# One-hots of a two-feature unit made by compares of 256 columns instead of 512

### Which function is being tuned?

```python
e = jnp.stack([tbl_0[ids[:, 0]], tbl_1[ids[:, 1]], ..., tbl_31[ids[:, 31]]], axis=1)  # 2048 x 32 x 128
dot_products = jnp.einsum('bfd,bgd->bfg', e, e)
iu, ju = jnp.triu_indices(32, k=1)
z = dot_products[:, iu, ju]                          # 496 products a sample
h = jnp.concatenate([z, dense_ctx], axis=1)          # 512 inputs
h = jnp.maximum(h @ W_top1 + b_top1, 0.0)
h = jnp.maximum(h @ W_top2 + b_top2, 0.0)
y = h @ W_top3
```

### What does the change do?

Each compare over a unit's two features (2 x 256 columns) becomes two compares, one for each feature. The one-hots, the slots and the handoff after four steps of the loop stay.

```diff
                     for kk in range(K_HALF):
                         k = h * K_HALF + kk
-                        last_op = nc.vector.tensor_scalar(onehot[:, (2 * u + h) % HALF_SLOTS, kk, :, :].rearrange("p e s -> p (e s)"),
-                                                          id_rows[:, slot, :, :].rearrange("p e s -> p (e s)"),
-                                                          row_no[:, k:k + 1], None, ALU.is_equal)
+                        for e in range(2):
+                            last_op = nc.vector.tensor_scalar(onehot[:, (2 * u + h) % HALF_SLOTS, kk, e, :],
+                                                              id_rows[:, slot, e, :], row_no[:, k:k + 1], None,
+                                                              ALU.is_equal)
                     last_op.then_inc(onehot_ready, 1)
```

### What did one profiled run look like?

One profiled execution on the slowest core, in us unless ns is written; L12 is line 12 of the kernel. 1 busy time (PEld: TensorE's weight loads), 2 busy tenths in 40 slices (PEclk: granted clock), 3 DMA queues, 4 the chain that ended last, 5 costly groups with the idle time before them and its releaser, 6 DMA issues.

```text
span 465.0 us, 11092 instructions
## 1 busy us (share of the span) xinstructions
PE 401.2 (86%) x4564; PEld 373.2 (80%) x4564; DVE 261.3 (56%) x489; ACT 125.0 (27%) x220; POOL 336.4 (72%) x324
## 2 busy tenths in 40 slices
PE   0464679999989999899799989999899997899688
PEld 0464678998979898899779879898779887798577
DVE  2385569782857456962657454771858445560410
ACT  1324310322122321432123321332122320242123
POOL 5777777777877777777777777777777777777400
PEclk9997979999999999999899998999999998999889
DMA  7969964643245713242334414252224412232100
GB/s 134 239 155 213 181 216 84 96 94 87 61 85 84 101 53 90 72 105 61 73 73 90 96 51 90 56 108 73 71 76 89 97 51 77 69 69 52 41 3 0
DMA packets 31293, 42.08 MB, mean 91 GB/s; under 512 B 11077, under 2 KB 24141, under 8 KB 31273
## 3 DMA queue, kind: packets, MB, share of 16 engines
q1 hardware_dynamic: 18936, 20.64, 22.7%
q0 software_dynamic: 10240, 20.99, 17.8%
q10 hardware_dynamic: 2096, 0.17, 0.4%
HBM read 41.77 MB, written 0.01 MB: 90 GB/s over the span
## 4 chain that ended last, share of the span: by engine, by line
PE 43%; POOL 24%; DMA 14%; issue 9%; DVE 5%; ACT 3%; SPq 1%; ACTq 0%; POOLq 0%; DVEq 0%
POOL gathered L242 24%; PE sel_ps L286 17%; PE gram_ps L305 8%; DMA pairs<-tables_selected 6%; PE work_ps L347 5%; DMA gathered<-table,tile_ids 5%; PE work_ps L339 5%; PE work_ps L268 4%; DVE pairs L615 2%; DMA x<-tables_selected 2%; PE work_ps L412 2%; DVE onehot L604 2%; DMA id_rows<-ids_selected 1%; PE work_ps L330 1%; ACT table_hi L537 1%
## 5 line engine op out<-in xcount | busy, mean ns | idle before, releaser
L242 POOL DMA_INDIRECT gathered<-table,tile_ids x320 | 336.2, 1051 | 100.4 <-issue 94.2
L286 PE MATMUL sel_ps<-onehot,table_hi 125*128 125x256 f32 x768 | 199.7, 298 | 29.1 <-DVE table_lo L638 17.0
L286 PE MATMUL sel_ps<-onehot,table_lo 125*128 125x256 f32 x768 | 194.6, 291 | 0.0
L604 DVE TENSOR_SCALAR onehot<-id_rows,row_no 128x512 fp32r<-128x512 int32 x384 | 162.1, 488 | 52.1 <-DMA id_rows<-ids_selected 28.9
L286 PEld LDWEIGHTS sel_ps<-onehot,table_hi 125*128 125x128 f32 x768 | 154.1, 201 | 30.8 <-DVE table_lo L638 17.0
L286 PEld LDWEIGHTS sel_ps<-onehot,table_lo 125*128 125x128 f32 x768 | 154.1, 201 | 0.0
L615 DVE STREAM_TRANSPOSE pairs<-gram_ps 32x1024 f32<-32x1024 f32 x60 | 74.8, 1246 | 103.5 <-PE gram_ps L305 77.5
L268 PE MATMUL work_ps<-ident,gathered 128*128 128x128 f32 x320 | 48.1, 284 | 29.8 <-DMA gathered<-table,tile_ids 16.7
L268 PEld LDWEIGHTS work_ps<-ident,gathered 128*128 128x128 f32 x320 | 35.9, 143 | 37.8 <-issue 21.9
L460 ACT ACTIVATE rows_T<-work_ps 128x512 f32<-128x512 f32 x80 | 44.9, 599 | 75.9 <-PE work_ps L268 75.8
L305 PEld LDWEIGHTS gram_ps<-rows_T 128*64 128x64 f32 x1920 | 57.3, 138 | 5.2 <-issue 5.0
(11 more groups left out here) (26 smaller groups left out, 84.3 us busy)
## 6 DMA issues: line engine op xcount, KB each, us to landing
id_rows<-ids_selected SPq DMA_DIRECT2D x48, 256.0 KB, 4.7
gathered<-table,tile_ids POOLq DMA_INDIRECT x320
pairs<-tables_selected SPq DMA_DIRECT2D x6, 448.0 KB
x<-tables_selected SPq DMA_DIRECT2D x6, 448.0 KB
w_sb<-w SPq DMA_DIRECT2D x1, 1024.0 KB, 9.5
w_sb<-w SPq DMA_DIRECT2D x1, 512.0 KB, 6.8
pairs<-tables_selected SPq DMA_DIRECT2D x6, 52.0 KB
x<-tables_selected SPq DMA_DIRECT2D x6, 52.0 KB
```

Of the source, the lines that this page charges most:

```text
L242: nc.gpsimd.indirect_dma_start(gathered[:, t, g, :], None, tables_gathered[g], bass.IndirectOffsetOnAxis(ap=slot_id, axis=0)).then_inc(chu ...
L286: last_op = nc.tensor.matmul(sel_ps[:, u % 2, e, :], part[0:SEL_P, 2 * u + e, k, :], onehot[0:SEL_P, (2 * u + h) % HALF_SLOTS, kk, e, :], ...
L604: last_op = nc.vector.tensor_scalar(onehot[:, (2 * u + h) % HALF_SLOTS, kk, :, :].rearrange("p e s -> p (e s)"), id_rows[:, slot, :, :].re ...
```

### How long did it take before?

| what | value |
|---|---|
| median of 3 runs | 468.6 us (468.15 to 469.34) |
| the profiled execution's own time | 466.97 us |
| its span in the profile | 465.0 us |
| TensorE matmuls busy (PE) | 401.2 us (86%) |
| GpSimd busy (POOL) | 336.4 us (72%) |
| VectorE busy (DVE) | 261.3 us (56%) |
| ScalarE busy (ACT) | 125.0 us (27%) |
| mean granted TensorE clock | 0.967 of full speed |

### What happened to the run time?

New time over old: 0.9804, so faster.

The change made the kernel faster: 458.34 us as the median of 10 runs (456.91 to 458.87), against 466.98 us for the kernel before over 10 runs (465.05 to 470.07). The ratio is 0.9804, with a 95% interval of 0.9777 to 0.9831. The profiled execution has a span of 455.0 us, 10.0 us less than before.

A forecast was written before the change was run, and what follows sets the result against it. GpSimd's nearly unbroken gathers and TensorE close behind were taken to limit the kernel in turn; 468.6 + 2.4 (compares) - 1.7 (gathers) gave about 469.3, put at 470.0 us because the stretch might not shrink, range 461 to 477 us.

The forecast's parts named there:

- The step that failed: GpSimd's gathers: waiting out shorter compares cuts each wait 0.25 to 0.17 us, longer bursts catch more; 11.6 becomes 9.9 us.
- the same term: GpSimd's gather stretch in the chain's 24%: about 11.6 us, falling to 9.9 us, a gain of 1.7 us.
- the 35 us of stretch: All GpSimd gathers: mean of 1051 ns against 0.94 us beside no compare, 0.11 us on each, some 35 us in all.
- The strongest case it named on the other side: Gathers' wait falls by much more than half; GpSimd regains 10 us or more, TensorE's waits shrink: about 461 us.
- The cost: VectorE's doubled compares: about 41 us more busy time, mostly hidden; +2.4 us shows, mostly during the table loads.
- the estimated 0.52: VectorE's pair of 256-column compares: 0.26 us each, 0.52 us together, 0.11 us more in each of 384 places.

### Why was the prediction wrong?

The prediction put the kernel at 470.0 us, in a range of 461 to 477 us, with the time more likely to rise than to fall. It took 458.34 us, against 466.98 us for the kernel before (the prediction had started from 468.6, the median of three runs).

**The main cause.** Splitting each compare in two took the stretch off GpSimd's gathers. Before, a gather that started in a burst of 512-column compares took 0.24 us longer than the usual 0.94 us (median); after, it takes 0.94 us. GpSimd is busy for 308.9 us instead of 336.2, its last gather starts at 408.8 us instead of 436.1, and TensorE, which had waited 16.7 us for gathers, waits for none. That the time follows GpSimd was shown by making it late again: with sixteen memsets behind every fourth gather and the compares left at 256 columns, the last gather came at 464.7 us and the kernel ended 28.2 us behind it, as the kernel before ends 28.9 us behind its last gather. The time was 495.61 us. TensorE's clock does not explain the gain: its matmuls were busy for only 3.6 us less, and the profiled execution with places cut into 384 and 128 columns had a mean granted clock of 0.974 instead of 0.981 and the same span, 454.9 us.

**The step that failed.** The prediction reasoned that a gather waits out the compare that is running, so that half the width would take a third off each wait (0.25 to 0.17 us), while bursts that last longer would catch more gathers; of 11.6 us, 9.9 would stay. That a gather waits for compares holds for the kernel before, and more gathers do start while a compare runs (139 against 73 behind 110 us). But the wait is not cut by a third, it is all but gone (21.2 us to 1.0 us over these gathers), and it has changed sides: 120 of the 139 gathers hold up a compare, where 1 of 73 did before. Nor is the width of the widest compare the reason. With places cut into 510 and 2 columns, later gathers in a burst take 0.94 us as well and the kernel takes 456.36 us; with one compare of 448 columns a place (the last 64 left out) gathers are stretched again by 0.17 us.

What the traces show in place of a shorter wait is that the two engines fall into step. Two places of two compares take 1.05 us, the compare that is held adds 0.20, and a gather is issued every 1.25 us, so each gather finds a compare that starts just 0.51 us into it and holds that one instead of waiting. Out of step, gathers are stretched in the changed kernel too: with sixteen memsets behind every fourth gather, 29 of 35 first gathers behind them that met compares took over 0.1 us more, and 1 of the 98 that followed. This is read from traces and not tested by a run of its own. In all four cuts (256 + 256, 384 + 128, 448 + 64, 510 + 2) a place takes the same 0.52 to 0.53 us, so no run tells the second compare from the time that a place takes. A memset of one column in front of each 512-column compare left 46 of 77 gathers stretched, instead of 62 of 73; why fewer stays open.

**The second error in the same term.** Only the 24% of the chain that gathers held was counted, 11.6 us of stretch. The gathers are issued back to back from the start to the end, so every stretched one delays the last: the whole 27.3 us came off the last gather. The prediction had read both facts, the unbroken issue and the 35 us of stretch, and still used the smaller number. The strongest case it named on the other side, that GpSimd gets back 10 us or more and TensorE's waits for gathers shrink, about 461 us, is what happened.

**The cost, right in kind and too small.** VectorE's compares were put at 41 us more, and became 76 us more: 0.62 us for a pair of compares instead of the estimated 0.52. Where no gather ends, a pair does take 0.52 us, though the estimate met this by luck: a straight line through its own two readings (0.18 us for 16 columns, 0.41 for 512) gives 0.29 us for one compare, not 0.26. What it left out is that VectorE would now be the one to wait: compares that a gather holds add up to about 33 us in the changed kernel, and to about 4 us before. Most of the cost is hidden, as forecast, but what shows is not 2.4 us: TensorE's first layer 1 starts 5.5 us later, and its waits for one-hots rose from 4.5 to 14.1 us. With wide compares kept for the work in front of the loop alone, layer 1 came 3.6 us earlier and the kernel took 453.45 us.

**Why 27.3 us became 10.0.** With the gathers early, TensorE sets the end: from the last gather to the end it is 46.2 us instead of 28.9, 17.3 us more. From 405 us on, the chain of waits holds TensorE and ScalarE alone, where it ran through the gathers before.

The Trainium skill, page "SBUF — State Buffer", section "Who interferes with whom", says that GpSimd and a VectorE instruction in a two-port mode share a port pair by an exclusive lock, so that whichever comes second waits for the whole instruction, and that GpSimd needs the pair to write the descriptors of its DMAs. The trace agrees that compares out of SBUF stretch gathers (0.24 us) and transposes out of PSUM do not (0.18 us over 51 gathers), and that the wait can fall on either engine. It does not agree that a gather keeps VectorE out for the whole of its time: compares that start in its first half microsecond run on, 0.26 us to the next one, and only the one that starts about 0.51 us into it is held, until its end.

### What carries over to other kernels?

Where one engine issues without a break, its last instruction moves by the whole of what each one loses, however small the engine's share of the chain; multiply the stretch by the count. A busier VectorE can be the cheaper one: cutting its wide instructions in two cost 76 us of its time and gave GpSimd 27 us, and a two-column instruction in between did as much as an even cut. Where two engines wait for each other, do not scale the wait with the width alone; look in the trace at which of them waits, and whether their rhythms fall into step. Then look for the stage that has no slack (here the start, in front of the loop) and keep the wide form there.

### What did the runs show of the hardware?

- With two VectorE compares a place, the wait between compares and gathers changed sides. With lone compares of 512 columns, 62 of 73 gathers were stretched (median 0.24 us) and 1 held a compare; with 256 + 256 columns, 2 of 139 were stretched by over 0.1 us and 120 held a compare, until the gather ended. VectorE's instructions grow by that: 510 columns take 550 ns on average beside 2 columns (0.48 us where no gather ends in them), and one copy of 16 columns took 0.30 us instead of 0.18.
- From the start of one compare to the next, where no gather ends in between, it was 0.13 us for 2 columns, 0.16 for 64, 0.20 for 128, 0.26 for 256, 0.33 for 384 and 0.40 for 512 (medians): 0.13 us is paid whatever the width, the rest grows with it.
- The Trainium skill, page "VectorE: DVE Perf Modes", section on the TRN2 errata, advises tiles of 512 elements and more, so that the fixed cost per instruction is paid less often. VectorE's time agrees (0.40 us for a place in one compare, 0.52 in two, where no gather ends); the kernel's time went the other way, 466.98 to 458.34 us.
- A memset of 0.14 us on GpSimd between two gathers cost no time: it fits into the 0.30 us that lie between them anyway (last gather at 407.9 us with 160 such memsets, 408.8 without).
